# Attention scores as three fp32r products of high and low parts in place of one fp32 product

### What does this kernel compute?

```python
q = rope(rms(x @ Wq))          # 8 heads of 64
k, v = rope(rms(x @ Wk)), x @ Wv   # 4 groups, put into the paged pool
scores = einsum('bghtd,bgsd->bghts', qg, k_all) * SCALE
scores = where(kpos <= pos and kpos > pos - 256, scores, -inf)
p = softmax(scores)
o = einsum('bghts,bgsd->bghtd', p, v_all)
x = x + o @ Wo
x = x + (x @ W2[id] + b2[id])                            # third layer
x = x + x @ W3 + scaled low-rank term of the adapter     # fourth layer
```

### What does the change do?

ScalarE now writes the turned keys as KTH, rounded to fp32r, and VectorE writes what is left, KTL, from bank 4. The queries of the next pair are split in the same way into QBH and QBL. The scores are the sum of QBH x KTH, QBH x KTL and QBL x KTH. TensorE waits for the low parts.

```diff
--- before.py
+++ after.py
@@ -1021,7 +1021,10 @@
             idxs = [idxs_e[:, i, :] for i in range(2)] + [sbt(f"idxs{i}", [CH, 2 * NCH], I32) for i in range(2, 4)]
             FM = [sbt(f"FM{i}", [P, SPAN]) for i in range(4)]
             QB = [sbt(f"QB{i}", [P, 2, KC, T]) for i in range(2)]
-            KT = [sbt(f"KT{i}", [P, GP, SPAN]) for i in range(2)]
+            KTH = [sbt(f"KTH{i}", [P, GP, SPAN], F32R) for i in range(2)]
+            KTL = [sbt(f"KTL{i}", [P, GP, SPAN], F32R) for i in range(2)]
+            QBH = [sbt(f"QBH{i}", [P, 2, KC, T], F32R) for i in range(2)]
+            QBL = [sbt(f"QBL{i}", [P, 2, KC, T], F32R) for i in range(2)]
             SM = [sbt(f"SM{i}", [P, SPAN]) for i in range(2)]
             PR = [sbt(f"PR{i}", [P, SPAN]) for i in range(2)]
             PT = [sbt(f"PT{i}", [CH, NCH, P]) for i in range(2)]
@@ -1055,7 +1058,10 @@
             s_w2in = [[sem(f"w2_in{i}{b}") for b in range(2)] for i in range(2)]
             s_ost = sem("out_stored")
             s_ktp = sem("keys_turned")
-            s_kt = sem("kt_ready")
+            s_kt = sem("kt_high")
+            s_ktl = sem("kt_split")
+            s_qh = sem("queries_high")
+            s_ql = sem("queries_split")
             s_s = sem("scores_done")
             s_mx = sem("max_ready")
             s_m = sem("masked_ready")
@@ -1232,7 +1238,12 @@
 
                 def keys(pr, b, gp):
                     act.wait_ge(s_ktp, at(pr.n, 4, 2 * b + gp))
-                    copy(KT[b][:, gp, :], bank[4][:, 0:SPAN]).then_inc(s_kt, 1)
+                    copy(KTH[b][:, gp, :], bank[4][:, 0:SPAN]).then_inc(s_kt, 1)
+
+                def queries_high(pr):
+                    act.wait_ge(s_qin[pr.par], at(pr.i, 16, 15))
+                    wait(act, s_s, 8 * (pr.n - 1))
+                    copy(QBH[pr.par][:, :, :, :], QB[pr.par][:, :, :, :]).then_inc(s_qh, 1)
 
                 def exp(p, u):
                     act.wait_ge(s_m, at(p, 8, u))
@@ -1282,6 +1293,8 @@
                         exp(p, 4)
                         exp(p, 5)
                         heads(p, 0)
+                        if not last_pair(pr):
+                            queries_high(pr.move(1))
 
                         probs(p, 4)
                         probs(p, 5)
@@ -1291,6 +1304,7 @@
                         exp(p, 7)
 
                 keys(Pair(0, 0), 0, 0)
+                queries_high(Pair(0, 0))
                 bodies(act, body)
 
             @block.vector
@@ -1299,6 +1313,14 @@
 
                 def low(dst, exact, high):
                     return v.tensor_tensor(dst, exact, high.bitcast(F32), ALU.subtract)
+
+                def keys_low(pr, b, gp):
+                    dve.wait_ge(s_kt, at(pr.n, 4, 2 * b + gp))
+                    low(KTL[b][:, gp, :], bank[4][:, 0:SPAN], KTH[b][:, gp, :]).then_inc(s_ktl, 1)
+
+                def queries_low(pr):
+                    dve.wait_ge(s_qh, at(pr.n, 1, 0))
+                    low(QBL[pr.par][:, :, :, :], QB[pr.par][:, :, :, :], QBH[pr.par][:, :, :, :]).then_inc(s_ql, 1)
 
                 def masked(pr, u):
                     p, k = pr.n, 2 * pr.par + u // 4
@@ -1344,6 +1366,7 @@
                         low(XTL3[:, :, :].rearrange("p k t -> p (k t)"), bank[7][:, :],
                             XTH3[:, :, :].rearrange("p k t -> p (k t)")).then_inc(s_xt3, 1)
                     if attention:
+                        keys_low(pr, 0, 1)
                         norm(p, 0)
                     if dense:
                         heads(q, 1)
@@ -1364,6 +1387,7 @@
                     if adapted and not last_dense(p):
                         out_sum(r, 6)
                     if attention:
+                        keys_low(pr, 1, 0)
                         norm(p, 1)
                     if dense:
                         dve.wait_ge(s_o, at(q, 1, 0))
@@ -1373,8 +1397,11 @@
                     if attention:
                         masked(pr, 4)
                         masked(pr, 5)
+                        keys_low(pr, 1, 1)
                         norm(p, 2)
                         heads(p, 0)
+                        if not last_pair(pr):
+                            queries_low(pr.move(1))
                     if dense:
                         dve.wait_ge(s_x2, at(q, 1, 0))
                         dve.wait_ge(s_bb, at(q, 32, 31))
@@ -1387,12 +1414,16 @@
                     if attention:
                         masked(pr, 6)
                         masked(pr, 7)
+                    if attention and not last_pair(pr):
+                        keys_low(pr.move(1), 0, 0)
                     if dense:
                         dve.wait_ge(s_xbb, at(q, 1, 0))
                         x3(q)
                     if attention:
                         norm(p, 3)
 
+                keys_low(Pair(0, 0), 0, 0)
+                queries_low(Pair(0, 0))
                 bodies(dve, body)
 
             @block.tensor
@@ -1410,7 +1441,7 @@
                 def keys(pr, b, gp):
 
                     k = 2 * pr.par + b
-                    wait(pe, s_kt, 4 * pr.n + 2 * b + gp)
+                    wait(pe, s_ktl, 4 * pr.n + 2 * b + gp)
                     if gp == 0:
                         pe.wait_ge(s_new[k], at(pr.i, 16 * NCH, 16 * NCH - 1))
                     for c in range(NCH):
@@ -1422,14 +1453,18 @@
 
                     p, b, gp = pr.n, j // 2, j % 2
                     if j == 0:
-                        pe.wait_ge(s_qin[pr.par], at(pr.i, 16, 15))
-                    pe.wait_ge(s_kt, at(p, 4, j))
+                        pe.wait_ge(s_ql, at(p, 1, 0))
+                    pe.wait_ge(s_ktl, at(p, 4, j))
                     wait(pe, s_mx, p * 8 + 2 * j)
-                    for g2 in range(2):
-                        rows = slice(g2 * HD, (g2 + 1) * HD)
-                        mm(bank[g2][:, 0:SPAN],
-                           QB[pr.par][rows, b, 2 * gp:2 * gp + 2, :].rearrange("p c t -> p (c t)"),
-                           KT[b][rows, gp, :], start=True, stop=True).then_inc(s_s, 1)
+                    products = ((QBH, KTH), (QBH, KTL), (QBL, KTH))
+                    for i, (queries, turned) in enumerate(products):
+                        for g2 in range(2):
+                            rows = slice(g2 * HD, (g2 + 1) * HD)
+                            last = mm(bank[g2][:, 0:SPAN],
+                                      queries[pr.par][rows, b, 2 * gp:2 * gp + 2, :].rearrange("p c t -> p (c t)"),
+                                      turned[b][rows, gp, :], start=i == 0, stop=i == 2)
+                            if i == 2:
+                                last.then_inc(s_s, 1)
 
                 def turn(p, u):
                     pe.wait_ge(s_pn, at(p, 8, u))
```

### Where does the old version spend its time?

The page is one execution under the profiler, slowest core; times in us unless marked ns, Lnnn a source line. Parts: engine busy times, 40 slices in busy tenths (PEclk is TensorE's granted clock), DMA queues, the critical chain, the costliest instruction groups (busy, mean ns, idle before and its releaser), DMA issues.

```text
span 1036.2 us, 24011 instructions
## 1 busy us (share of the span) xinstructions
PE 996.3 (96%) x6438; PEld 714.0 (69%) x6438; DVE 660.8 (64%) x1928; ACT 537.1 (52%) x1337; POOL 541.4 (52%) x597
## 2 busy tenths in 40 slices
PE   8998999999768999999999999999999999999998
PEld 6676777677536777666777666677776677777666
DVE  5898898667735555566656556665655665655562
ACT  4347777666444454555545455454545544544551
POOL 3554544437655545556555555555555555555500
PEclk9999999999969999999999999999999999999999
DMA  4333443365347767777767877867767666776741
GB/s 141 117 132 126 161 141 127 125 210 166 123 123 228 218 197 232 227 204 233 231 196 224 226 207 236 228 201 229 220 203 227 217 211 208 234 210 194 226 153 60
DMA packets 95337, 196.16 MB, mean 189 GB/s; under 512 B 31346, under 2 KB 40114, under 8 KB 87110
## 3 DMA queue, kind: packets, MB, share of 16 engines
q1 hardware_dynamic: 63942, 149.49, 45.1%
q0 software_dynamic: 30784, 44.16, 15.9%
q10 hardware_dynamic: 576, 2.10, 0.5%
HBM read 195.08 MB, written 33.56 MB: 221 GB/s over the span
## 4 chain that ended last, share of the span: by engine, by line
PE 62%; DMA 5%; issue 3%; POOL 1%; POOLq 0%; DVE 0%; ACT 0%; DVEq 0%; ACTq 0%
PE bank L93 14%; PE bank L1476 10%; PE bank L1430 8%; PE bank L1451 8%; PE bank L1438 8%; PE bank L1526 5%; PE bank L1406 3%; PE bank L1417 3%; PE bank L1530 3%; DMA KVE<-in_pool,idxs_e 2%; DMA KV<-in_pool,idxs 2%; DMA KVE<-kv_scratch,idxs_e 1%; POOL KVE L1142 1%; POOL KV L1142 0%; PE bank L1497 0%
## 5 line engine op out<-in xcount | busy, mean ns | idle before, releaser
L1307 DVE CUSTOM_DVE_ANT_0 SM<-bank,FM 128x336 f32<-128x336 f32 x256 | 129.8, 507 | 63.8 <-PE bank L1430 39.1
L1240 ACT ACTIVATE PR<-SM,nb 128x336 f32<-128x336 f32 x256 | 147.5, 585 | 7.2 <-DVE nb L1311 6.3
L1142 POOL DMA_INDIRECT KV<-kv_scratch,idxs x96 | 96.5, 1005 | 103.5 <-DMA KV<-in_pool,idxs 81.1
L1142 POOL DMA_INDIRECT KVE<-kv_scratch,idxs_e x93 | 93.7, 1008 | 108.4 <-DMA KVE<-in_pool,idxs_e 83.5
L1231 ACT ACTIVATE PT<-bank 112x384 f32<-112x384 f32 x256 | 111.2, 488 | 57.4 <-PE bank L1438 57.4
L1476 PE MATMUL bank<-W,XT 128*64 128x512 f32 x512 | 124.1, 605 | 0.0
L1132 POOL DMA_INDIRECT KV<-in_pool,idxs x96 | 98.2, 1023 | 46.0 <-issue 25.7
L1132 POOL DMA_INDIRECT KVE<-in_pool,idxs_e x90 | 91.8, 1020 | 45.4 <-issue 25.8
L93 PE MATMUL bank<-wqh,XTH 128*128 128x512 f32 x256 | 105.4, 412 | 9.4 <-DVE XTL L500 6.5
L1438 PE MATMUL bank<-ident,PR 128*112 128x128 f32 x768 | 109.2, 279 | 3.0 <-DVE PR L1318 3.0
L1430 PE MATMUL bank<-KT,QB 64*128 64x336 f32 x512 | 109.0, 503 | 2.6 <-DMA QB<-qt_scratch 1.7
(11 more groups left out here) (201 smaller groups left out, 2199.1 us busy)
## 6 DMA issues: line engine op xcount, KB each, us to landing
W<-in_w SPq DMA_DIRECT2D x64, 1024.0 KB
FM<-mask SPq DMA_DIRECT2D x64, 168.0 KB, 5.8
X<-in_x SPq DMA_DIRECT2D x32, 256.0 KB, 2.8
x_scratch<-X SPq DMA_DIRECT2D x32, 256.0 KB
qt_scratch<-QT SPq DMA_DIRECT2D x32, 256.0 KB, 2.9
QB<-qt_scratch SPq DMA_DIRECT2D x32, 256.0 KB
XB<-x_scratch SPq DMA_DIRECT2D x32, 256.0 KB
BB<-in_b SPq DMA_DIRECT2D x64, 128.0 KB, 4.9
```

The costliest lines, as they stand in the source:

```text
L1142: pool.indirect_dma_start(out=KV[k][:, c, :], out_offset=None, in_=kv_d, in_offset=bass.IndirectOffsetOnAxis(ap=idxs[k][:, NCH + c:NCH + c ...
L1240: nc.scalar.activation(PR[u % 2][:, :], SM[u % 2][:, :], ACT.Exp, bias=nb[:, u:u + 1], scale=SCALE, accum_out=rs[:, u:u + 1]).then_inc(s_e, 1)
L1307: v.tensor_tensor_reduce(out=SM[u % 2][:, :], in0=bank[u % 2][:, 0:SPAN], in1=FM[k][:, :], scale=1.0, scalar=-3e38, op0=ALU.add, op1=ALU.m ...
```

### What were the times without the change?

| | |
|---|---|
| median of 3 runs | 1039.29 us (1038.94 to 1041.71) |
| the profiled execution, its time | 1037.98 us |
| its span | 1036.2 us |
| granted TensorE clock, mean | 0.986 |
| TensorE busy | 996.3 us, 96% |
| VectorE busy | 660.8 us, 64% |
| ScalarE busy | 537.1 us, 52% |
| GpSimd busy | 541.4 us, 52% |
| chain that ended last | PE 62%, DMA 5%, issue 3% |

### What did the forecast say?

The prediction took TensorE, never waiting in the attention loop, as the bound: 1039.3 - 28 (score steps) + 14 (VectorE) + 1 (loop's start) = 1026 us, range 1010 to 1050.

### Did it help?

New time over old: 0.9951, so close to no change.

The changed kernel takes 1035.25 us in the median of 10 runs (1032.92 to 1038.73), against 1040.46 us of the kernel before in runs on the same chips (1038.89 to 1042.15). The ratio is 0.9951, with a 95% interval of 0.9938 to 0.9965: 5.2 us faster.

The account below looks back on a forecast made before the run.

Parts of the forecast that it names:

- The saving of a score step: TensorE's score step in the attention loop: 0.77 us falls to 0.50 to 0.60 us, saving about 0.22 us x 128 = 28 us.
- The prediction's 0.17 us for a product of 336 columns: Score step: one single-record product, on the line between 512 columns (0.233 us) and 128 (0.108 us), takes about 0.17 us.
- the new order: Score step: neighbouring products lie on different row groups, so six products make three overlapped steps, 0.50 to 0.60 us.
- What VectorE gives back: VectorE's queue: the queries' subtraction pushes XBB and two maxima, XB3 ends about 0.5 us late; charge 0.45 us x 32 = 14 us.
- The start: Start of the attention loop: a charge of 1 us.
- The way to the other side: Score step: fp32r products on two row groups don't overlap, 1.02 us a step, total 1079 us; chance of slower 0.18.

### Why was the prediction right and wrong?

The direction and the kind of the two large terms were right, and both sizes were off. The forecast was 1026 us, 13 to 14 us less than before; measured were 5.2 us less. The saving was put 14 us too high and the loss to VectorE 7 us too high; the second error hid half of the first, by luck.

**The saving of a score step: predicted 0.22 us, measured 0.11 us. This is the step that failed.** The prediction read the fp32 step of 0.77 us as two row groups that overlap only in part, because both records of one product come before those of the other, and put the new step at 0.50 to 0.60 us. But the fp32 products had overlapped in full already. TensorE's timeline of the kernel before, at one score step (start us, length us; x2 are the two row groups):

```profile
700.54 0.55 PE L1430 MATMUL bank<-KT,QB 64*128 64x336 f32 x2
...
700.92 0.45 PE L1430 MATMUL bank<-KT,QB 64*128 64x336 f32 x2
...
701.30 0.87 PE L1438 MATMUL bank<-ident,PR 128*112 128x128 f32 x6
```

The first records of the two row groups start 6 ns apart (700.537 and 700.543), and the second ones 7 ns apart, 0.386 us after the start of the step. The rest of the step was a fixed part that the change leaves in place. With one fp32r product in place of three a step took 0.35 us, with three 0.66 us: 0.155 us for each further pair, and 0.20 us fixed. Before, the step was that 0.20 us and two stages of (0.77 - 0.20) / 2 = 0.28 us, which fits the fp32 products of the expert layer (0.43 us from stage to stage for 512 columns, 0.28 us for 336 by that); now it is 0.20 us and three of 0.155. The prediction's 0.17 us for a product of 336 columns was near the mark; what it put at nothing was the fixed part. So the saving is 4 x 0.11 = 0.44 us of a pair, 14 us over 32, and not 28. With the three products of one row group put ahead of those of the other, a step still took 0.66 us, so the new order, from which the prediction took its overlap, brings nothing. The Trainium skill, page "TensorEngine Tiling (Array Packing)", section "Key Properties", says that a change of tiling mode drains TensorE; the fixed 0.20 us, about half before the second product and half after the last, agrees with that. The sum had no such term. No run separates a drain from other fixed costs, and the cause of the 0.20 us stays open. One row bears on it: in the changed kernel the weight load of the first products starts only with them, after 0.17 us in which the weight loads waited for nothing that the profile shows, while the loads of the second and third products (708.55 and 708.70 us) start 0.15 us ahead of theirs.

```profile
708.44 0.19 PEld L1463 LDWEIGHTS bank<-KTH,QBH 64*128 64x128 f32 x2 [0.17 <-issue]
```

**What VectorE gives back: predicted 0.45 us of a pair, measured 0.23 us.** The prediction had the queries' subtraction push XBB (XB2 and the third layer's bias) and two maxima, so that XB3, the output of the third layer, came late for TensorE. The queue behaves as described: the subtraction for the queries stands ahead of XBB and of the last two maxima, and the keys' subtraction takes the gap ahead of XB3. But the place of the wait was wrong, one step too late. TensorE waits for the keys' low part before the first score step, and not for XB3 or the last probabilities behind it. Shown by three runs: with the low parts left out, with the queries' split moved early, and with XBB moved out of the queue, the steady pair was 22.11 us each time instead of 22.34. From the values to the first score step 0.97 us pass in the changed kernel and 0.75 us without low parts. Over 32 pairs that is 7 us. In the total none of the three gave all of it: the medians were 1030.01, 1035.42 and 1033.47 us against 1035.25 us, and in each of the three traces the stretch from the end of the first stage to pair 4 was longer (111.3 to 112.3 us instead of 107.1).

**The start: predicted 1 us, measured about that.** From the end of the first stage to the first scores 15.4 us pass instead of 14.0; by the second score step of pair 4 the difference is 0.6 us (107.1 against 106.5).

**The sum.** 14 us saved, 7 us given back and 1 to 2 us at the start leave 5 to 6 us; 5.2 us were measured. Over pairs 4 to 30 alone the two traces differ by 586.8 - 582.6 = 4.2 us. The whole profiled executions differ by 1.8 us only (1037.98 and 1036.15 us), since the first stage, which the change doesn't touch, ended 2.4 us later in the changed kernel's; a single trace doesn't give the total to better than that.

**The way to the other side** (fp32r products on two row groups don't overlap, 1.02 us a step) didn't come about: the two products of a stage start 3 to 4 ns apart in the median of 128 steps, and 42 ns at most.

**The main cause of the measured 5.2 us:** three fp32r products on each row group take 0.11 us less than one fp32 product in each of 128 score steps (0.66 us instead of 0.77), and half of that is lost again in the steady pairs to one wait of 0.2 us in each, before its first score step, because the queries' and keys' subtractions lengthen VectorE's queue there. The two parts were measured by themselves: the splits with the fp32 product kept took 1043.82 us (3 us slower than before), the three products without any subtraction 1030.01 us (about 11 us faster).

Less work on TensorE alone would bring little more: with a single product instead of three, 1.24 us less of TensorE's work in a pair, a pair took 22.08 us and the whole 1030.33 us in one run, since TensorE then waited for the keys' low parts and for the gathers.

In the steady part TensorE's waits in the changed kernel look small (us in total, times, longest, from 400 to 1000 us; L1463 is the score step, L1448 the turning of gathered keys):

```profile
PE bank L1463 <- DVE KTL L1315: 0.4, 2, 0.2
PE bank L1463 <- issue: 0.3, 2, 0.2
PE bank L1448 <- DMA KVE<-kv_scratch,idxs_e: 0.3, 1, 0.3
```

The list has 1.0 us in all, while 0.23 us for each of some 26 pairs is 6 us. Busy time shows more of it, 596.1 of these 600 us against 600.0 in the kernel before, though 99% looks like a full engine. The ends of matmuls are modelled and cover the rest; the whole gap shows in the distance between starts and in the chain of waits.

### What carries over to other kernels?

Before you scale a short group of matmuls by the columns it streams, look at the starts of its records one by one: they show whether the row groups overlap already, and what part of the group is fixed. A product split into more and cheaper ones saves only on what streams (here 0.57 us of a step became 0.46, and 0.20 stayed). A split also puts work on the engines that make its operands; find the place in their queue where the slack is smaller than the new instruction, and look for an older instruction there that can go elsewhere (here XBB, into a wait for ScalarE). Look also at where the wait stands: the first of the three products needs the high parts alone, yet TensorE waits for KTL ahead of it. A wait behind the first product was not tried. When TensorE gets quicker, expect the next limit at once: here a wait that cost 0.11 us of a pair with the fp32 product cost 0.23 us with the three quicker ones.

### What did the runs show of the hardware?

- Where a 64-row product follows products of another shape on the array, and where it is followed by them, TensorE spends about 0.1 us each inside the score step: in the changed kernel the second pair of score products starts 0.26 us after the first, the third 0.15 us after the second, and the next operation 0.25 us after the third. The neighbours pay as well, alike in both kernels: the last stage of the values ahead takes 0.21 us instead of 0.11, the first matmul of the turn behind 0.16 instead of 0.11. The values' step shows such a cost too, 0.15 us. In the kernel before it takes (chain of waits, start us, length us) 0.81 us behind full-array products and 0.66 us behind the expert layer, whose products are 128*64 on the array as the values' are 112*64:

```profile
699.80 0.81 PE bank L1451 x12
...
711.87 0.66 PE bank L1451 x12
```

- TensorE didn't keep to the program's order between row groups: with all three products of one group ahead of the other's, the fourth matmul of the program started 10 ns after the first and 0.25 us ahead of the second, by the operands that the records name, in each of 128 steps of one profiled run. The Trainium skill, page "TensorE: Matmul & The Clock Gate", section "The mechanism", calls matmuls strict FIFO in their starts and ends; these records and the unchanged 0.66 us of the step don't agree, and the measurement decides.
- An fp32r product of 336 columns, on 64 rows and with one on the other row group at its side, costs 0.155 us, 0.46 ns a column, as the 512-column ones do (0.233 us); those of 128 columns take 0.108 us, 0.84 ns a column.
